# A two-layer decoder on one core: three score banks and one helper bank in PSUM in place of two and two, and the rotary projection in two steps

## What was changed

The ring of score banks grows from two to three, and the ring of helper banks shrinks from two to one. The rotary projection used two helper banks at once, the plain one and the one with permuted columns. It becomes two steps: `perm` fills the helper bank, VectorE multiplies it by the sines; `proj` then fills the same bank, VectorE multiplies it by the cosines and adds the two.

```diff
-NST, NMX, NMI, NPT, NQS = 2, 3, 2, 8, 3
+NST, NMX, NMI, NPT, NQS = 3, 3, 1, 8, 3
@@ plan
     def self_project(ph, b):
         rope = ph == SELF0
-        return [(("proj", ph, b, "q"), 1 + rope), (("proj", ph, b, "k"), 1 + rope), (("v", ph, b), 1)]
+        halves = [[(("perm", ph, b, which), 1)] if rope else [] for which in "qk"]
+        return halves[0] + [(("proj", ph, b, "q"), 1)] + halves[1] + [(("proj", ph, b, "k"), 1), (("v", ph, b), 1)]
@@ tensor
                         helper_read(pe, helper_of[("xT", ph, b)])
                         name = (WQ if which == "q" else WK)[ph]
-                        names = [name, name[:2] + "p0"] if ph == SELF0 else [name]
-                        for k, nm in enumerate(names):
-                            helper_free(hb + k)
-                            three(mi[:, (hb + k) % NMI, :], w(nm), w(nm, 1), xh[:, b], xl[:, b])\
-                                .then_inc(sem("helper_filled"), 1)
+                        helper_free(hb)
+                        three(o, w(name), w(name, 1), xh[:, b], xl[:, b]).then_inc(sem("helper_filled"), 1)
+                elif kind == "perm":
+                    ph, b, which = args
+                    once("pack_low", needs_pack[ph])
+                    helper_read(pe, helper_of[("xT", ph, b)])
+                    name = f"w{which}p0"
+                    helper_free(hb)
+                    three(o, w(name), w(name, 1), xh[:, b], xl[:, b]).then_inc(sem("helper_filled"), 1)
@@ vector
+                elif kind == "perm":
+                    helper_filled(dve, hb)
+                    dve.wait_ge(sem("const_loaded"), 16)
+                    if nth[key]:
+                        dve.wait_ge(sem("cf_ready"), nth[key])
+                    eng.tensor_tensor(rope[:, 1], o, cst("sin"), ALU.mult).then_inc(read_sem(hb), 1)
                 elif kind == "proj" and args[0] == SELF0:
                     ph, b, which = args
-                    helper_filled(dve, hb + 1)
+                    helper_filled(dve, hb)
                     dve.wait_ge(sem("const_loaded"), 16)
                     if nth[key]:
                         dve.wait_ge(sem("cf_ready"), nth[key])
                     eng.tensor_tensor(rope[:, 0], o, cst("cos"), ALU.mult).then_inc(read_sem(hb), 1)
-                    eng.tensor_tensor(rope[:, 1], mi[:, (hb + 1) % NMI, :], cst("sin"), ALU.mult).then_inc(read_sem(hb + 1), 1)
+                    helper_read(dve, helper_of["perm", ph, b, which])
                     helper_read(dve, hb)
-                    helper_read(dve, hb + 1)
                     if nth[key]:
                         dve.wait_ge(sem("cl_ready"), nth[key])
                     eng.tensor_tensor(cf[:], rope[:, 0], rope[:, 1], ALU.add).then_inc(sem("cf_ready"), 1)
```

## What the kernel has to compute

```
q, k, v = proj(Wq), proj(Wk), proj(Wv)              # 16 heads of 8
q, k = _apply_rope(q, k, cos, sin)                  # q * cos + q_rot * sin
scores = jnp.einsum('bhqd,bhkd->bhqk', q, k) / jnp.sqrt(jnp.float32(dk))
out = jnp.einsum('bhqk,bhkd->bhqd', _softmax(scores), v)
...
x = x + _L0_attn_ref(_layernorm(x), ...)            # self
x = x + _L0_xattn_ref(ctx, ctx, _layernorm(x), mask, ...)   # cross
x = x + _L0_ffn_ref(_layernorm(x), ...)             # shared expert + 8 routed ones
x = x + _L1_attn_ref(_layernorm(x), ...)
x = x + _L1_xattn_ref(_layernorm(x), ctx, ...)
x = x + _L1_ffn_ref(_layernorm(x), ...)
```

## Baseline

| | us |
|---|---|
| median of 3 runs | 1295.06 (1286.02 to 1300.44) |
| the profiled execution | 1286.77 |
| its span in the profile | 1285.0 |
| PE busy | 1100.6 (86%) |
| VectorE (DVE) busy | 979.7 (76%) |
| ScalarE (ACT) busy | 850.2 (66%) |
| GpSimd (POOL) busy | 327.2 (25%) |
| granted TensorE clock, mean | 0.936 |

### Its profile

How to read it: one execution, slowest core, us unless ns; L and a number is a source line. 1 busy time by engine, 2 the same in 40 slices (tenths; PEclk the granted TensorE clock), 3 DMA queues, 4 the chain that set the end, 5 groups by cost and what they waited for, 6 DMA issues and landing times.

```text
span 1285.0 us, 25343 instructions
## 1 busy us (share of the span) xinstructions
PE 1100.6 (86%) x8859; PEld 577.5 (45%) x8859; DVE 979.7 (76%) x2154; ACT 850.2 (66%) x1503; POOL 327.2 (25%) x304
## 2 busy tenths in 40 slices
PE   5897888888999777799977988898789988799998
PEld 1222222224554455566743222222157765566666
DVE  4889797943443687999979688878466546899998
ACT  2675666775666666688853677777644446688886
POOL 3103010030000553466532000000000004465553
PEclk8887898988999799999988799999999998899999
DMA  3100000000000000000000000000000000010001
GB/s 127 65 1 1 1 20 1 1 2 1 2 1 1 19 20 20 20 28 30 21 1 19 2 1 1 1 1 2 1 1 1 2 9 19 20 30 20 28 12 35
DMA packets 13795, 18.83 MB, mean 15 GB/s; under 512 B 1563, under 2 KB 8219, under 8 KB 13544
## 3 DMA queue, kind: packets, MB, share of 16 engines
q1 hardware_dynamic: 13672, 17.20, 4.3%
HBM read 16.15 MB, written 1.05 MB: 13 GB/s over the span
## 4 chain that ended last, share of the span: by engine, by line
PE 42%; DVE 26%; issue 9%; ACT 7%; POOL 1%; DVEq 0%; ACTq 0%; POOLq 0%
DVE x L1439 9%; PE pv L1043 7%; DVE cross L597 4%; PE st L1019 4%; PE mx L993 4%; ACT pt L836 2%; DVE on L597 2%; PE mi L1050 2%; PE mx L920 2%; DVE xn L1238 1%; PE mx L922 1%; PE mx L921 1%; PE st L920 1%; PE st L922 1%; PE st L921 1%
## 5 line engine op out<-in xcount | busy, mean ns | idle before, releaser
L836 ACT ACTIVATE pt<-st 128x512 f32<-128x512 f32 (+1 forms) x608 | 337.7, 596 | 158.2 <-PE st L1019 92.5
L1275 DVE TENSOR_REDUCE mneg<-mx 128x1 f16<-128x512 f32 x512 | 324.4, 686 | 54.3 <-PE mx L993 52.9
L877 ACT ACTIVATE pt<-st,b 128x512 f32<-128x512 f32 x288 | 198.0, 688 | 101.3 <-PE st L922 89.2
L1019 PE MATMUL st<-qs,ks 32*128 32x512 f16 x512 | 162.4, 404 | 48.2 <-ACT pt L836 36.2
L686 POOL TENSOR_TENSOR rstd<-veps,minus_half 128x4 f32<-128x4 f32 x24 | 24.2, 1010 | 552.7 <-DVE veps L1229 552.6
L920 PE MATMUL mx<-w2h,cross 128*128 128x128 f16 x768 | 143.1, 223 | 24.7 <-DVE x L1447 23.9
L597 POOL TENSOR_TENSOR cross<-pt,cross 128x512 f16<-128x512 f32 x102 | 125.1, 1233 | 153.5 <-ACT cross L756 150.3
L993 PE MATMUL mx<-ks,qs 32*128 32x512 f16 x512 | 149.8, 410 | 9.2 <-DVE mneg L1275 7.4
L1043 PE MATMUL pv<-pt,va 128*32 128x512 f32 x1024 | 154.0, 677 | 2.3 <-ACT pt L836 2.3
L1439 DVE SCALAR_TENSOR_TENSOR x<-b,gate,x 128x128 f32<-128x128 f32 x240 | 153.3, 639 | 0.7 <-DVE x L1423 0.2
L922 PE MATMUL mx<-w2h,cross 128*128 128x128 f16 x768 | 142.9, 223 | 0.0
(11 more groups left out here) (201 smaller groups left out, 2121.8 us busy)
## 6 DMA issues: line engine op xcount, KB each, us to landing
w1f<-in_w SPq DMA_DIRECT2D x18, 256.0 KB, 2.6
w2f<-in_w SPq DMA_DIRECT2D x18, 256.0 KB, 2.6
wf<-in_pack SPq DMA_DIRECT2D x1, 1416.0 KB, 5.9
b<-in_b SPq DMA_DIRECT2D x18, 64.0 KB, 3.0
x<-in_x SPq DMA_DIRECT2D x4, 256.0 KB, 7.2
out_x<-x SPq DMA_DIRECT2D x4, 256.0 KB, 2.4
const<-in_const SPq DMA_DIRECT2D x1, 852.0 KB, 6.6
const<-in_const SPq DMA_DIRECT2D x1, 669.0 KB, 4.2
```

The source lines that it names most:

```text
L836: eng.activation(pt[0:rows, t % NPT, :], st[0:rows, u % NST, :], ACT.Exp, scale=scale)\
L877: eng.activation(hid[:, unit % 2, ft, :], st[:, u % NST, :], ACT.Gelu_apprx_tanh, bias=b1[:, int(ph == FFN1), e, ft:ft + 1]).then_inc(sem( ...
L1019: mm(st[:, u % NST, :], ks[r, ks_slot[ph, n], tile(kt)], qs[r, slot_of[ph, n], :], start=True, stop=True)\
L1275: eng.tensor_reduce(mneg[:, n % 2, qt, r:r + 1], mx[:, u % NMX, :], AX.X, ALU.max, negate=True)\
```

## Measured

The kernel now needs 4.4% more time.

| | before | after |
|---|---|---|
| median, us (lowest to highest, 4 runs each) | 1290.62 (1286.02 to 1300.44) | 1359.89 (1345.20 to 1366.48) |
| span of the profiled execution | 1285.0 | 1364.5 |
| PE, VectorE, ScalarE busy | 1100.6, 979.7, 850.2 | 1109.0, 976.5, 844.7 |
| granted TensorE clock, mean | 0.936 | 0.914 |

The change makes the kernel slower: ratio 1.0445, 95% interval 1.0313 to 1.0576. Two of the four executions of the changed kernel (1366.29 us, which is the profiled one, and 1366.48 us) fell into a slower state and do not count in the ratio, which compares the mean of the other two, 1349.4 us, with 1291.9 us before. That is a loss of 57 us. The two traces differ by 79.5 us, so stage times read from them overstate the loss by some 22 us, and no trace shows in which stages.

The account below looks back on a forecast made before the run. In self-attention no engine had much slack; with a third score bank VectorE's row maxima would limit a group. Helper-bank hand-offs add 61 us, the score bank removes 26: +35 us, forecast 1322 us, range 1288 to 1350.

Parts of the forecast that it names:

- 37 of stacks: Self-attention, one helper bank: query stacks waiting for VectorE add 32 us in 32 groups, key stacks behind mask transposes 5 us.
- 6 of rotary hand-offs: Rotary projections for three more batches: twelve hand-offs at the helper bank, by estimate 0.5 us each, add 6 us.
- 22 for the score bank: Self-attention: the third score bank removes PE's waits for ScalarE to empty one, about 0.7 us in each of 32 groups.
- its strongest rival: Whole kernel: deeper score queue hides hand-offs; 41 us of waits go, some 25 us of hand-offs remain, 1279 us; no separate chance.
- the opening and the second cross-attention: Kernel's opening and second cross-attention: hand-offs at the single helper bank add perhaps 4 us together.
- Cross 0, forecast +14 us: First cross-attention: with one helper bank, mask transposes (mT) following output transposes (sb) cost about 14 us over 16 groups.
- -4 us with the experts: Feed-forward phases: the third score bank removes 4 us of PE's 5.2 us of waits for ScalarE to empty a bank.

## Afterwards

### Why the direction was right and the size only just

The main cause of the measured outcome is the loss of the second helper bank in the two cross-attentions. The changed kernel took 1.0445 times the time of the kernel before. With the third score bank lent as a second helper bank in the second cross-attention (cross 1) alone, the ratio was 1.0183, and that stage went back from 166.5 to 120.2 us; lent in the first one (cross 0) too, that stage went back from 126.5 to 108.2 us, and the ratio was 1.0022 (0.9984 to 1.0061). So the cross-attentions hold nearly all of the 57 us lost.

The forecast was 1322 us with a range of 1288 to 1350, slower by over 1% at a chance of 0.68. The direction and the mechanism (hand-offs at a single helper bank) were right. The time that the ratio stands for, 1349.4 us, lies just inside the range; the median of all four executions, 1359.9 us, lies beyond it. That it came so near is in part luck, since two errors offset each other. For the self-attentions the sum had 21 us net (37 of stacks and 6 of rotary hand-offs, less 22 for the score bank), and the traces show 4.7 us (+6.4 and -1.7); for the opening and cross 1 it had 4 us, and the traces show 51.1. The forecast also starts from the profiled execution (1287 us) and its strongest rival from the median (1295 us); from one base they would stand 51 us apart, not 43. Point by point:

1. **The term that was mis-sized: the opening and the second cross-attention, put at "perhaps 4 us".** They add 6.0 and 45.1 us between the traces. I had looked at waits in self-attention, where a helper bank has one reader and PE has scores to do meanwhile. A query projection of cross 1 is read by ScalarE (0.60 us) and then by VectorE (0.69 us), and in the opening of the stage little else is planned for PE between two of them. With one bank PE stands still for 1.50 us behind each of the first two and for 0.98 us behind most of the later ones: the first twelve take 41.6 us instead of 20.1, the lower granted clock included. Later the output transposes wait behind a projection for both readers, up to 1.75 us, and the other twenty take 86.1 us instead of 66.5. Signs of it were in the trace before: VectorE idled 36.6 us at exactly this subtraction, waiting for ScalarE's copy, and PE waited for it up to 1.0 us at a time even with two banks.

2. **Not forecast: the granted clock.** It stayed at 0.50 for about 50 us in cross 1, where before it rose to 1.00 within some 7 us. That looked like half of the loss, and it was less: with six filler matmuls ahead of each of eleven projections the clock was back at 1.00 within 10 us, two projections followed each other after 2.22 us instead of 2.94, and the stage still took 160.2 us instead of 166.5, the cost of the fillers included. By estimate the clock is worth some 8 of the 45 us; the fillers took part of it back. The Trainium skill ("TensorE: Matmul & The Clock Gate", section "A second HAM failure mode: psum-queue depth-cycling") tells of a kernel whose PE idles shortly between groups of matmuls as it cycles through PSUM banks, so that its clock goes to and fro between the two levels. The trace agrees in part: the low clock came with such idling and went where fillers took its place (0.50 in the windows from 970 to 1010, 1.00 with the gaps filled), but here it stayed low instead of going to and fro.

3. **Cross 0, forecast +14 us: measured +18.3.** The mechanism was as said. The maxima's transposes waited for VectorE to read the bank of the output transposes; the trace of the changed kernel puts 6.5 us of idle time in 8 waits down to that, and 4.6 us in 6 more waits of the same transposes down to ScalarE. Further short waits for other helpers make up the rest.

4. **Self-attention, hand-offs forecast at +43 us with the rotary steps: about right for a group, high in all.** With one helper bank and two score banks a group took 13.47 us instead of 12.43, +1.04 us, where I had put 1.0 us on the query stack and taken most of the key stack's wait as hidden. Over both self-attentions the trace with one helper bank and two score banks was 28.5 us longer than before (21.6 and 6.9). The rotary steps, priced at 6 us with one bank, were a little cheaper: in self 0 PE's waits for VectorE's rotary products rose from 1.6 us in 3 waits to 5.0 in 9. With two helper banks they cost nothing: with the bank counts of before and the two steps alone the kernel took 1288.2 us, ratio 0.9974 (0.9935 to 1.0013).

5. **The third score bank, forecast -22 us in self-attention and -4 us with the experts.** In self-attention the traces of the one-helper kernel with two score banks and of the changed kernel differ by 23.8 us (15.2 in self 0, 8.6 in self 1, which is no more than self 1 varies by itself, see below), about the 22 us forecast, and by 0.50 us in the group that was timed. With the experts it gave nothing: PE's 5.2 us of waits for a hidden layer's bank have vanished from the list, and the stages still took 284.4 and 239.2 us against 282.2 and 236.0. VectorE is busy 240.7 of 282.2 us there, and over the whole span PE's waits for VectorE to read the `mx` banks into x, most of them in the experts, went from 28.0 to 28.9 us, so PE probably only arrives earlier at its next wait; that was not tried.

6. **The strongest way to the other side, 1279 us, with hand-offs hidden behind a deeper score queue,** did not come. The queue is in order: a helper step that waits holds up the scores behind it, and in the timed group VectorE had no work for 1.09 us at the query stack.

Of the stages outside the cross-attentions, the opening's 6.0 us remained in every run with one helper bank there. Self 1 took between 221.9 and 230.4 us in kernels that are alike in it, at granted clocks between 0.93 and 0.88; what sets this difference was not tried.

### What to carry to other kernels

Before a ring of buffers is shortened, go through every stage that uses it, and add up for each user the time from fill to last read; where two engines read in turn, that is a sum, and the ring wants a second buffer there even if it looks idle elsewhere. A bank count need not be one number for the whole kernel: a bank that scores can use in one stage can serve as a helper in another. And count a gain from a longer queue only where the engine behind it has slack.

PSUM's size makes this a trade: by the Trainium skill ("PSUM — Partial Sum Buffer", section "Specifications (TRN2)") there are eight banks a partition; both versions use eight (2+3+1+2 and 3+3+1+1), and no run here tried more.

### What the runs showed of the hardware that was not expected

- PE's granted clock stayed at 0.50 for about 50 us, in which PE was busy 63% to 71% of the windows between 970 and 1010 us; with filler matmuls in the gaps it was at 1.00 within 10 us. That clock is worth some 8 us of the stage's 45 by the estimate from the spacing of projections (2.94 and 2.22 us); what remains are waits that come at either level.
- A helper bank's turn in cross 1 keeps PE waiting 1.50 us for 1.29 us of reading (0.60 and 0.69) when nothing stands between two projections: 0.2 us go into the hand-offs.
